# Rebuilding the last stage of a two-layer adaLN network: weights folded on the chip, a transposed residual, paired down products

### What does this kernel compute?

```python
# layer 0: latent attention with rope, then a mixture of 8 experts (top 2), 256 tokens, width 128
...
mod = (_silu(L1_c) @ L1_wmod).reshape(16, 6, 1, -1)
sa, ca, ga, sb, cb, gb = (mod[:, k] for k in range(6))
ga = (2 * (ga >= 0) - 1) * jnp.maximum(jnp.abs(ga), 0.25)     # gb alike
h = _layernorm(x) * (1 + ca) + sa
x = x + ga * _L1_attn_ref(h, ...)          # causal, "rational" softmax, ends in out @ w_out.T
h = _layernorm(x) * (1 + cb) + sb
x = x + gb * _L1_ffn_ref(h, ...)

def _L1_ffn_ref(x, W, Wp, bp, sim, temp, Wd0..Wd3, Wu0..Wu3):  # ranks 1, 2, 4, 8: 15 in all
    base = x @ W.T
    proj = _l2norm(x @ Wp.T + bp, axis=1)                      # 32 columns
    logits = proj @ _l2norm(sim, axis=0) * jnp.exp(jnp.minimum(temp, CLAMP_MAX))
    lw = softmax(logits); top1 = argmax(lw)                    # 4 adapters
    ret = where(arange(4) == top1, lw, 0.0)
    return base + sum(ret[k] * (x @ Wd[k].T) @ Wu[k].T for k in range(4))
```

### What does the change do?

The new kernel multiplies weights on the chip, per batch element: the output projection of the second attention by its gate (`w_og`), the up weights by the last gate (`w_upg`), and the joined weights by scale and gate, less their mean over the channels (`w_fold`), with the shift and the bias in a row `brow`. The similarity goes into the joined weights as 19 further columns (each rank's adapter repeated, and the four by themselves). TensorE adds the transposed residual to the transposed output projection in PSUM, and the layer norm's root is applied after the joined matmul. ScalarE takes the root, the squares and the exponentials with their sums. The choice of adapter works on repeated columns with a priority row. The division by the sum of exponentials is applied in the last multiply-add.

In the diff the removed lines of the last VectorE part are left out; they stand in `dve_c` above.

Elsewhere: down products run in pairs, expert additions one chunk later, ten filler matmuls stand after the first weight product (`KEEP`), each weight product is computed 4 times as wide (`WIDE`, the surplus is overwritten or unread), and all four order strings are new. A stream W makes the folded weights.

```diff
+        w_og = [w_qkv0[:, 0:P], w_o[1]]
+        w_fold = [w_qkv0[:, P:P + FFN1], w_ffn1]
+        w_upg = [w_qkv0[0:RTOT, P + FFN1:2 * P + FFN1], w_up1]
+        brow = [tt[i][:, 0:FFN1] for i in range(B)]
...
-            act_turned(act, i, "d", SCORE[i][0][:, 0:T], modcols[:, i, 1, 4:5], modcols[:, i, 1, 3:4], h_t[i][:, :])
-            yield
-            act.wait_ge(*pjt_done(i, 1))
-            act.activation(pj_t[i][:, :], SCORE[i][0][0:PROJ, 0:T], ACT.Copy).then_inc(pjt_ready.of(i), 1)
-            yield
-            act.wait_ge(*lg4_shifted(i, 1))
-            act.activation(ex4[i][:, :, :], lg4[i][:, :, :], ACT.Exp).then_inc(exp4_ready.of(i), 1)
+            act.wait_ge(*midt_done(i, 1))
+            act.activation(h_t[i][:, :], EXTRA[i][0][:, 0:T], ACT.Copy).then_inc(h_ready["d"].of(i), 1)
+            yield
+            act.wait_ge(*var_ready["d"](i, 1))
+            act.activation(rstd[i][:, :], vareps[i][:, :], ACT.Abs_reciprocal_sqrt).then_inc(rstd_ready["d"].of(i), 1)
+            yield
+            act.wait_ge(*pd_ready(i, 1))
+            for t in range(NT):
+                last = act.activation(pjsq[i][:, t, :], pd[i][:, t, 0:PROJ], ACT.Square, accum_out=pj_ss[i][:, t:t + 1])
+            last.then_inc(pjss_ready.of(i), 1)
             yield
             act.wait_ge(*drt_done(i, 1))
             act.activation(dr_t[i][:, :], SCORE[i][0][0:RTOT, 0:T], ACT.Copy).then_inc(drt_ready.of(i), 1)
+            yield
+            act.wait_ge(*lg4_shifted(i, 1))
+            act.wait_ge(*pjinv_ready(i, 1))
+            for t in range(NT):
+                last = act.activation(ex4[i][:, t, :], lg4[i][:, t, :], ACT.Exp, scale=pj_inv[i][:, t:t + 1],
+                                      accum_out=st4[i][:, 3, t:t + 1])
+            last.then_inc(exp4_ready.of(i), 1)
...
+            if n == 1:
+
+                pe.wait_ge(*x_b_ready(i, 1))
+                for t in range(NT):
+                    pe.matmul(EXTRA[i][0][:, t * P:(t + 1) * P], x_b[i][:, t, :], identf[:, :], start=t == 0,
+                              stop=False, skip_group_check=True)
             yield
             pe.wait_ge(*yt_copied[n](i, 1))
             pe.wait_ge(loads["late"], 32)
-            for t in range(NT):
-                last = pe.matmul(SCORE[i][1][:, t * P:(t + 1) * P], y_nt[i][:, t * P:(t + 1) * P], w_o[n][:, :],
-                                 start=True, stop=True)
+            if n == 1:
+                pe.wait_ge(prep["gated"], i + 1)
+                pe.matmul(EXTRA[i][0][:, 0:T], w_og[i][:, :], y_nt[i][:, :], start=False, stop=True,
+                          skip_group_check=True).then_inc(midt_done.of(i), 1)
+            dst, w = (SCORE[i][1], EXTRA[i][1])[n], (w_o[0], w_og[i])[n]
+            for t in range(NT):
+                last = pe.matmul(dst[:, t * P:(t + 1) * P], y_nt[i][:, t * P:(t + 1) * P], w[:, :],
+                                 start=True, stop=True, skip_group_check=n == 1)
             last.then_inc(attn_out[n].of(i), 1)
...
-                    while down + LAG[i] + (down % CH == 0) <= i * NCH + c:
-                        yield
-                        pe_down(pe, *divmod(down, NCH))
-                        down += 1
+                    while down + 1 + LAG[i] <= i * NCH + c:
+                        for _ in range(2):
+                            yield
+                            pe_down(pe, *divmod(down, NCH))
...
-            pe_turn(pe, i, "d")
-            yield
             pe.wait_ge(*h_ready["d"](i, 1))
-            for t in range(NT):
-                last = pe.matmul(both[:, t * T:t * T + P + PROJ + RTOT], h_t[i][:, t * P:(t + 1) * P], w_ffn1[:, :],
-                                 start=t == 0, stop=False, skip_group_check=True)
+            pe.wait_ge(prep["fold"], 2 * i + 2)
+            for t in range(NT):
+                last = pe.matmul(both[:, t * T:t * T + FFN1], h_t[i][:, t * P:(t + 1) * P], w_fold[i][:, :],
+                                 start=t == 0, stop=t == 1, skip_group_check=True)
             last.then_inc(ffn1_done.of(i), 1)
...
+            pe.wait_ge(*x_mid_ready[1](i, 1))
+            for t in range(NT):
+                last = pe.matmul(EXTRA[i][0][:, t * P:(t + 1) * P], dr_t[i][:, t * P:(t + 1) * P], w_upg[i][:, :],
+                                 start=t == 0, stop=t == 1, skip_group_check=True)
             last.then_inc(ffn1_out.of(i), 1)
+
+        def pe_weights(pe):
+
+            ones = bp_col[:, :].to_broadcast([PROJ, P])
+            for i in range(B):
+                yield
+
+                if i == 0:
+                    pe.wait_ge(prep["modcols"], 2)
+                    pe.wait_ge(prep["wsim"], 1)
+                    pe.wait_ge(*pv_copied[0](1, 2))
+                else:
+                    pe.wait_ge(prep["fold"], 2 * i)
+                pe.matmul(BROW, modcols[:, i, 1, 3:4].to_broadcast([P, P]), w_ffn1[:, :], start=True, stop=False,
+                          skip_group_check=True)
+                pe.matmul(BROW[:, P:P + PROJ], ones, identf[0:PROJ, 0:PROJ], start=False, stop=False,
+                          skip_group_check=True)
+                pe.matmul(BROW[:, FFN1 - NS:FFN1], ones, simn[:, :], start=False, stop=True, skip_group_check=True)\
+                    .then_inc(prep["brow_pe"], 1)
+                yield
+                pe.wait_ge(prep["fold"], 2 * i + 1)
+                pe.wait_ge(prep["brow"], i + 1)
+                pe.matmul(MEAN, mean_col[:, 0:1].to_broadcast([P, P]), w_fold[i][:, :], start=True, stop=True,
+                          skip_group_check=True).then_inc(prep["mean_pe"], 1)
...
+                    for _ in range(KEEP):
+                        pe.matmul(ROW0[:, 0:T], blank[:, 0:P], blank, start=True, stop=True, skip_group_check=True)
...
-                    last = pe.matmul(WEFF[n][:, g * 24:(g + 1) * 24], wd3[:, n, g, :],
-                                     u2[:, n, :, :].rearrange("p h d -> p (h d)"), start=True, stop=True)
+
+                    last = pe.matmul(WEFF[n][:, g * 24:(g + WIDE) * 24].rearrange("p (k c) -> p k c", k=WIDE),
+                                     wd3[:, n, g, :],
+                                     u2[:, n, :, :].rearrange("p h d -> p (h d)").unsqueeze(1)
+                                     .to_broadcast([P, WIDE, 24]), start=True, stop=True)
                 last.then_inc(prep["weff_pe"], 1)
...
-            gate = rows[:, i, (GA0, GA1)[n]:(GA0, GA1)[n] + 1, :]
-            dve.wait_ge(prep["rows"], i + 1)
             dve.wait_ge(*attn_out[n](i, 1))
-            chain(dve.tensor_tensor(xn[i][:, :, :], SCORE[i][1][:, 0:T].rearrange("p (t c) -> p t c", t=NT),
-                                    gate.to_broadcast([P, NT, P]), ALU.mult))
-            yield
-            chain.wait()
-            dve.tensor_tensor(x_mid[n][i][:, :, :], xn[i][:, :, :], (x_in, x_b)[n][i][:, :, :], ALU.add)\
+            made = (SCORE[i][1], EXTRA[i][1])[n][:, 0:T].rearrange("p (t c) -> p t c", t=NT)
+            if n == 0:
+                dve.wait_ge(prep["rows"], i + 1)
+                chain(dve.tensor_tensor(xn[i][:, :, :], made, rows[:, i, GA0:GA0 + 1, :].to_broadcast([P, NT, P]), ALU.mult))
+                yield
+                chain.wait()
+                made = xn[i][:, :, :]
+            dve.tensor_tensor(x_mid[n][i][:, :, :], made, (x_in, x_b)[n][i][:, :, :], ALU.add)\
                .then_inc(x_mid_ready[n].of(i), 1)
...
-                    if c % CH == LAG[i] - 1 and c >= CH:
+                    if c % CH == LAG[i] and c >= CH:
...
+            dve.wait_ge(*aggregated(i, 1))
+            dve.tensor_scalar(vareps[i][:, :], meanvar[i][:, :, 1], EPS_LN, None, ALU.add).then_inc(var_ready["d"].of(i), 1)
+            yield
+            dve.wait_ge(prep["brow"], i + 1)
+            chain(dve.tensor_tensor(xn[i][:, :, :], x_mid[1][i][:, :, :],
+                                    brow[i][:, 0:P].unsqueeze(1).to_broadcast([P, NT, P]), ALU.add))
             yield
             dve.wait_ge(*ffn1_done(i, 1))
+            dve.wait_ge(*rstd_ready["d"](i, 1))
+            for t in range(NT):
+                last = dve.scalar_tensor_tensor(out=pd[i][:, t, :], in0=both[:, t, P:FFN1], scalar=rstd[i][:, t:t + 1],
+                                                in1=brow[i][:, P:FFN1], op0=ALU.mult, op1=ALU.add)
+            last.then_inc(pd_ready.of(i), 1)
+            yield
+            dve.wait_ge(*pd_ready(i, 1))
+            down, wide, four = pd[i][:, :, PROJ:PROJ + RTOT], pd[i][:, :, PROJ + RTOT:TAIL - NR], pd[i][:, :, TAIL - NR:TAIL]
+            chain(dve.tensor_reduce(st4[i][:, 0, :], wide, AX.X, ALU.max))
+            yield
+            chain.wait()
+
+            for t in range(NT):
+                last = dve.scalar_tensor_tensor(out=chosen[i][:, t, :], in0=wide[:, t, :], scalar=st4[i][:, 0, t:t + 1],
+                                                in1=prio[:, :], op0=ALU.is_equal, op1=ALU.mult)
             chain(last)
             yield
+            for t in range(NT):
```

(128 more changed lines are left out.)

128 lines of the change are left out of this document (48 added, 80 removed).

### Where does the old version spend its time?

The page is one execution under the profiler, slowest core; times in us unless marked ns, Lnnn a source line. Parts: engine busy times, 40 slices in busy tenths (PEclk is TensorE's granted clock), DMA queues, the critical chain, the costliest instruction groups (busy, mean ns, idle before and its releaser), DMA issues.

```text
span 225.6 us, 4302 instructions; the slowest of 8 cores (223.8 to 225.6 us)
## 1 busy us (share of the span) xinstructions
PE 193.6 (86%) x1633; PEld 151.1 (67%) x1633; DVE 148.1 (66%) x445; ACT 107.6 (48%) x237; POOL 69.4 (31%) x92
## 2 busy tenths in 40 slices
PE   7899786799959999999999999999956968977373
PEld 5795554466535689999999999999942454434241
DVE  0225899857988578765465745764477697874752
ACT  2004455379345654334322433456794498951410
POOL 7144299904856202411400100000026214451110
PEclk9755699589997999999999999999995599979655
DMA  6999111011640301000000000000000000000001
GB/s 134 288 317 331 61 48 46 1 49 50 147 133 0 96 0 49 1 0 3 0 3 0 0 3 1 1 3 0 3 0 0 0 3 0 3 1 3 1 0 47
DMA packets 4853, 10.31 MB, mean 46 GB/s; under 512 B 608, under 2 KB 2016, under 8 KB 4704
## 3 DMA queue, kind: packets, MB, share of 16 engines
q1 hardware_dynamic: 4832, 10.03, 15.2%
HBM read 9.77 MB, written 0.26 MB: 44 GB/s over the span
## 4 chain that ended last, share of the span: by engine, by line
PE 59%; DVE 21%; DMA 6%; ACT 5%; issue 3%; SPq 3%; POOL 1%; DVEq 0%; ACTq 0%
PE bank L917 13%; PE bank L895 7%; PE bank L896 6%; PE bank L897 6%; DMA ratio<-in_gu 6%; DVE negmax L1199 5%; PE bank L796 3%; DVE q_t L1144 3%; PE bank L749 3%; DVE probs L1352 2%; PE bank L672 2%; PE bank L692 2%; PE bank L753 2%; PE bank L747 1%; PE bank L799 1%
## 5 line engine op out<-in xcount | busy, mean ns | idle before, releaser
L895 PE MATMUL bank<-tt_hi,gu_hi 128*128 128x256 f32 x128 | 41.1, 321 | 1.0 <-DVE hidden L1306 0.9
L623 ACT ACTIVATE silu_g<-bank 128x256 f32<-128x256 f32 x64 | 24.1, 388 | 37.4 <-PE bank L897 34.9
L1306 DVE TENSOR_TENSOR hidden<-silu_g,bank 128x256 f32<-128x256 f32 x64 | 26.0, 413 | 17.6 <-ACT silu_g L623 17.3
L917 PE MATMUL bank<-w_down,hidden 128*128 128x128 f32 x256 | 36.4, 275 | 0.1
L896 PE MATMUL bank<-tt_lo,gu_hi 128*128 128x256 f32 x128 | 35.8, 280 | 0.0
L897 PE MATMUL bank<-tt_hi,gu_lo 128*128 128x256 f32 x128 | 35.8, 280 | 0.0
L917 PEld LDWEIGHTS bank<-w_down,hidden 128*128 128x128 f32 x256 | 32.8, 191 | 0.8 <-issue 0.3
L438 POOL TENSOR_SCALAR_AFFINE_SELECT probs<-probs 128x256 f32<-128x256 f32 (+1 forms) x24 | 13.5, 573 | 56.7 <-DVE probs L1352 56.5
L489 POOL TENSOR_TENSOR gu_lo<-ratio,gu_hi 128x512 fp32r<-128x512 f32 x16 | 20.2, 1274 | 25.5 <-ACT gu_hi L630 25.5
L895 PEld LDWEIGHTS bank<-tt_hi,gu_hi 128*128 128x128 f32 x128 | 24.2, 189 | 2.4 <-DVE hidden L1306 1.9
L896 PEld LDWEIGHTS bank<-tt_lo,gu_hi 128*128 128x128 f32 x128 | 24.2, 189 | 0.1
(11 more groups left out here) (212 smaller groups left out, 394.0 us busy)
## 6 DMA issues: line engine op xcount, KB each, us to landing
ratio<-in_gu SPq DMA_DIRECT2D x16, 256.0 KB, 2.8
w_down<-in_L_ffn_down_proj SPq DMA_DIRECT2D x1, 2048.0 KB, 16.9
probs<-in_wd SPq DMA_DIRECT2D x3, 512.0 KB, 6.3
ratio<-in_wmod_b SPq DMA_DIRECT2D x1, 640.0 KB, 11.8
late<-in_late SPq DMA_DIRECT2D x1, 622.0 KB, 10.1
x_in<-in_L_attn_x SPq DMA_DIRECT2D x2, 128.0 KB, 6.9
out<-x_a SPq DMA_DIRECT2D x2, 128.0 KB, 1.9
ratio<-in_wmod_a SPq DMA_DIRECT2D x1, 128.0 KB, 5.5
```

What stands on the lines that cost most here:

```text
L623: act.activation(silu_g[:, c % 2, :], GU[i][c % len(GU[i])][:, 0:T], ACT.Silu).then_inc(silu_done.of(i), 1)
L895: pe.matmul(dst, gu_hi[:, n, c, :], tt_hi[i][:, :], start=True, stop=False, skip_group_check=True)
L917: last = pe.matmul(BOUT[:, t * P:(t + 1) * P], hidden[:, (i * NCH + c) % HIDDEN, t * P:(t + 1) * P], w_down[:, c, :], start=k == 0 and t = ...
L1306: dve.tensor_tensor(hidden[:, (i * NCH + c) % HIDDEN, :], silu_g[:, c % 2, :], GU[i][c % len(GU[i])][:, T:2 * T], ALU.mult).then_inc(hidde ...
```

### How long did it take before?

| | before |
|---|---|
| time, median of 3 (lowest, highest) | 229.15 us (227.71, 229.28) |
| the profiled execution's own time | 227.36 us |
| its span | 225.6 us |
| busy PE, DVE, ACT, POOL over the span | 193.6, 148.1, 107.6, 69.4 us |
| stretch 0 to 40 us: granted TensorE clock | 0.82 to 14 us, then 0.84 |
| stretch 40 to 76 us: PE busy, DVE busy, clock | 30.45, 29.94, 0.91 |
| stretch 196 to 226 us: PE busy, DVE busy, clock | 17.32, 17.14, 0.68 |

### What was predicted before the run?

The change was to act mainly on the second batch's serial path in the last stage, with TensorE nearly full in the expert stage: 229.15 - 7.1 - 2 - 0.5 = 219.5 us, range 215.5 to 223.5.

### Did it help?

The edit saved 2.4% of the run time.

The changed kernel takes 222.69 us (median of 4, 222.1 to 223.3) against 229.22 us before in the same comparison; the ratio is 0.976, with a 95% interval of 0.972 to 0.979. That is 6.5 us less by the medians, where 9.6 were forecast. Ratios compare executions in the chip's usual, faster state alone, while medians are over all executions, so that the two can differ a little. The profiled execution took 222.93 us, with a span of 221.2 us on its slowest core.

What follows compares the result with a forecast made beforehand.

Steps and rivals of the forecast that it cites:

- the last path: Last stage, second batch alone, output projection to last addition: serial path of 15.4 us becomes some 8.3, so 7.1 us less.
- the start: First weight products and projection: fillers and wider products hold the clock; 2 us less taken, not the 4 the rows allow.
- the expert stage: TensorE busy for 98.66 of 104 us; paired down products save, folding costs, 0.5 us less net.
- the overlap: Last stage: the wider matmul (1.55 becomes 1.7 us) runs beside the statistics.
- ScalarE's branch: Last stage: branch through ScalarE's squares, GpSimd's power and the exponentials, claimed about as long as the 8.3 us path.
- counter-case: Low-clock fillers and wide products delay attention 5 us, folding takes 2 more, table load 1.28 on last path: 230 us; slower 0.03.
- pairs: Expert stage: paired down products halve changes between weight kinds, some 30 x 0.08, about 2 us less.
- folding: Folding the weights adds some 1.5 us each to VectorE and TensorE, partly on the path.

### Why was the prediction right in its direction and too high in its gain?

**The main cause: the last path is shorter.** The prediction let the path from the second element's output projection to the end shrink from 15.4 to 8.3 us, 7.1 less. The trace has 8.3, and from that element's residual addition to the end 6.69 us instead of 13.69, the same on all eight cores: 7.0 less. This is the main cause of the gain: the start became 4.6 us shorter too, but all of that is used up by the end of the expert stage. Before, TensorE's pieces stood on that path at a granted clock of 0.52 to 0.53; after, none stands on it, and its length doesn't follow the clock. Which of the removed pieces gave how much is argued from the path, not shown one by one. One of them was put back: with the joined matmul made to wait for the root of the variance again, the stretch behind that element's addition took 8.1 to 9.0 us, still 4.7 to 5.6 less than before. The kernel as a whole nevertheless took 229.57 us against 229.13 for the kernel before. The same wait of the first element lengthened the stretch between the two residual additions from 10.7 to 12.5 us on the two cores where TensorE's clock stayed full, and to 13.5 to 15.4 on the six where the granted clock there fell to between 0.68 and 0.88. So by this run the overlap's own part of the 7.0 us is 1.4 to 2.3; the rest of that loss is what a wait in a fixed TensorE stream does to the work behind it.

**A sum that was right with pieces that weren't.** That forecast and trace both say 8.3 us is in part luck. The prediction put TensorE's turning and up-projection on the last path at the prices of the kernel before (2.2 us), and named ScalarE's branch as about as long. The branch is the path: table load 1.28, the other element's exponentials 0.67, squares 0.43, GpSimd 0.22 and 0.76, exponentials 0.68, division and last multiply-add. The prediction kept the table load for its counter-case; it is on the path in the likely one. In the kernel before the same load ran off the path, beside the statistics. The Trainium skill, "ScalarE: Activation LUTs", section "What ACT_TABLE_LOAD costs", gives about 1283 ns for a load; the trace agrees with its 1283. The same section adds a drain of about 1380 ns to every switch; in the trace the load starts 0.02 us after the activation ahead of it ends and the exponential 0.01 us after the load, so none is seen here, and the measurement decides.

**The start: a term sized at half.** It was put at 2 us, since fillers and wider products would cost time themselves. They cost almost nothing: the product of 96 columns takes 2.02 us where that of 24 took 1.97, and the fillers stand in a pause. The projection ended 4.6 us earlier, and with both taken out of the changed kernel its end came 4.1 us later in the traces, and the kernel took 227.82 us (ratio 0.993 against 0.976). So without them the rest of the change would have gained 1.7 us, and not 6.5. The gain also needs the rest: fillers and wide products alone in the kernel before gave 228.67 us against 229.13, as ScalarE waits there for an expert weight load ahead of the projection's copies. That it is the new orders which let the gain through is read from these traces; they weren't run alone.

The clock explains the length of the start. The granted clock of the first 14 us rose from 0.82 to 1.00 on the slowest cores, that is from a mixture of 1.2 and 2.4 GHz to 2.4 alone. A rule that gaps in TensorE's work only cost their own length would have given 1.8 us for the pause ahead of the second weight product; the rows gave 1.7 more in the product after it (3.61 to 1.92) and 1.8 more in the projection (3.75 to 1.96). But the pause that the fillers fill is not shown to be the cause. In the kernel before, the clock fell on every core between 8.0 and 10.9 us, and on four of them 0.2 to 2.1 us before this pause began, while TensorE did the narrow first product or the small one behind it (on the slowest core at 8.91 us, with the pause from 9.07 to 10.90). In the changed kernel it fell on no core before 18.5 us. Fillers and wide products were always put in or taken out together, so which of the two held it stays open; and in two of the other profiled executions with both in place it still fell early, on one core each, at 7.4 and 8.4 us. The Trainium skill, "TensorE: Matmul & The Clock Gate", section "What's actually happening", says that a throttled state is the default and that activity releases it. The trace agrees in so far as more TensorE work in this stretch went with a clock that stayed up. It doesn't show the default: in both kernels the granted clock is 1.00 in the first 1.1 us, before TensorE's first instruction, and there the measurement decides.

**The way from the projection to the first values matmul: a step put at nothing.** The prediction has no term for this stretch of the first attention. The changed kernel takes 2.7 us more for it. This isn't the start's gain trickling away, as with fillers and wide products taken out that matmul comes at 50.1 us instead of 47.3 in the kernel before, 2.8 later. One part is TensorE's wait for GpSimd's power of the similarity norm, 0.5 to 0.8 us on four cores and 2.1 to 2.2 on the other four; in the one trace with the power taken earlier, the end came 0.7 us earlier. The other 2.0 weren't traced to a cause.

**The expert stage: the step that failed most.** The prediction said 0.5 us less on balance, 2 us from pairs against 1.5 us of folding that would be only partly on the path. From the first values matmul to the last down product the changed kernel takes 2.8 us more (121.3 instead of 118.5), so this term is 3.3 us off. Folding was mis-sized: with its products computed twice, the stage from the first expert to the last down product took 89.3 us instead of 86.5, and the kernel 226.76 (ratio 0.986). TensorE is busy for 86.2 of 86.8 us there, and the second set's 2.8 us are paid in whole, nearly twice the 1.5 counted. The pairs (two down products in a row, so that the kind of weights changes half as often) did not pay in the way that was claimed either: four chunks take 4.60 us in pairs and 4.62 singly, so the 0.08 us per change of weight kind can't be added up. With single downs back in the changed kernel, the kernel took 226.64 us (ratio 0.986) and the stage was 3.0 us longer, in part through waits for VectorE and ScalarE, so pairs do matter inside the new orders; how much they would bring in the old ones is open.

That 2.8 stands for folding and for the whole stretch is no proof that folding is all of it. The folding products stand behind the first expert matmul, and from there to the last down product the changed kernel is only 0.8 us slower than the one before (86.8 against 86.0). The other 2.0 are lost ahead of it, where none of them runs. Part of the second element's first attention has moved there: its residual addition ends at 86.0 us instead of 90.4. How far this, pairs and later additions make up for folding isn't shown.

**The ledger.** Start 4.6 less, then 2.7 more up to the first values matmul and 2.8 more up to the last down product, nothing on balance between there and the second element's residual addition, 7.0 less after it: 6.1 less in the profiled executions, 6.5 by the medians. The forecast of 9.6 had 2, nothing, 0.5 less, nothing and 7.1. So it was too high because it missed 2.7 us ahead of the first values matmul and 3.3 from there to the last down product. It would have missed by more if the start had not brought 2.6 more than it was given.

### What carries over to other kernels?

Where one engine is full, work that is moved into that stretch costs its whole length, even if it comes off a latency-bound tail; doubling it once gives its price (2.8 us here). A faster first step is worth something only if the in-order streams of the other engines let it through: the same fillers and wide products brought 4.1 us in the changed kernel and nothing in the one before, where ScalarE stood at a load. In a serial tail, look at which in-order stream stands behind a wait. A single wait in TensorE's stream, 1.8 us long and met by both elements, took back the whole gain of 2.4%, in part because the granted clock fell behind it. And where two stretches have the same difference, look whether the work stands in that stretch before one is put down to the other.

### What did the runs show of the hardware that was not expected?

Sixteen f32 matmuls with 128x128 weights and 96 columns take 2.02 us, with 24 columns 1.97, and their weight loads 1.86 us in both: in this case the 72 further columns came almost free. A matmul's record can shorten or lengthen without a change of the stage: the first one after a change of weight kind shows 0.36 us instead of 0.28, and the steady stretches are as long either way. The stretch after the last residual addition is 6.68 to 6.70 us on all 40 core traces of the five kernels that have the changed tail without an added wait, at whatever clock. In the kernel before, on four of the eight cores TensorE's clock fell while it was busy with the first narrow product or the small one behind it, 0.2 to 2.1 us ahead of the pause that seems to explain it.
